# Row maxima of attention on 64 rows of TensorE, in batches of four, with the row of maxima sent in two halves

## The chip, the core and the metric

One NeuronCore of one Trainium2 chip. The metric is the device time of one execution in microseconds (us), the median of several runs.

## What is computed

A transformer block on x of 2048 tokens by 128 channels, in f32: attention with 16 heads of 64, a residual and a layer norm, then a mixture of 8 experts of which the best 2 are taken, a residual and a layer norm. The part around the change is the attention:

```python
latent_kv = x @ w_kv_down
kv = latent_kv @ w_kv_up              # k, v: 16 heads of 64
q = (x @ w_q)
att = jnp.einsum('bqhd,bkhd->bhqk', q, k) * scale
att = jnp.where(causal, att, -jnp.inf)
att = jax.nn.softmax(att, axis=-1)
y = jnp.einsum('bhqk,bkhd->bqhd', att, v)
...
x = _layernorm(x + y @ w_out)
x = _layernorm(x + ffn(x))
```

## The kernel before, in words

**Numbers as pairs.** Most f32 operands are held as a high and a low f16 part, so that a product is several f16 matmuls. Q and K of a pair of heads lie in `pair_qk` (q high, q low, k high, k low). For each head `lay_out` (line 396) copies them by DMA from there into `ops[h]`, four matrices of 128 partitions by 2048: QA (q high twice, in rows 0 to 63 and 64 to 127), KA (k high over k low), QB (q low, and in row 64 the row of maxima), KBS (k high, and a constant in row 64).

**The softmax in two passes.** Scores are made transposed (keys in partitions), so the maximum of a query's row can't be had from them. It is made ahead, a head early. For each tile of 128 queries `t` and chunk of 512 keys `g` up to the diagonal, `("max", h, t, g, i)` in `do_work` (line 511) is one matmul of 128 rows and up to 512 columns into a work bank (line 520); on the diagonal a second one adds the causal mask (line 523). DVE reduces the bank to one number per query (line 986). There are 40 such items a head: 28 of 512 columns and four each of 384, 256 and 128. When all are in, DVE reduces the parts and scales them (lines 1007 and 1009), `("row", h)` transposes them on PE (line 531), DVE copies the result to `max_rows` (line 997), and SP sends it by DMA into row 64 of QB (`max_row`, line 407). For the first head, in the set-up, this is done in two halves of eight tiles.

**The scores.** A head's lower triangle is cut into 36 units (`UNITS`), each up to 512 queries by 128 keys or two blocks that fill that. `score` (line 550) makes two matmuls for each block, KA by QA and KBS by QB (lines 572 and 575), and on the diagonal a mask between them (line 574). ACT takes the exponential (line 832). `pv_hi` (lines 591, 592) multiplies the high part of the probabilities by V, `pv_lo` (line 602) the low part, which DVE (line 1016) or POOL (line 1253) has made by a subtraction; `LO_ON_POOL` says which unit goes where, by `POOL_SHARE`: 30% of the width to POOL outside units 8 to 29, 80% within.

**The order.** All engines walk the same list of steps, one step for each unit, 72 for a pair of heads, `LEAD` steps ahead of the loop over pairs. In step n PE does the scores of unit n+1, the first work item of the step, `pv_hi` of unit n-1, the second item, `pv_lo` of unit n-2, and the rest (`steps_of`, line 606). `pair_work` (line 112) puts the items into steps: the 40 maxima of the other head are spread over steps 8 to 28 of a head by their width, the row is at step 31, the next pair's q and k chunks (`qk`, in the first head of a pair) over steps 11 to 29, v at 8 and 9, the transposes of the heads' outputs (`turn`, in the second head) at 10, 17, 28 and 43. A `qk`, `v` or `turn` item is emptied by ACT and then by DVE (line 940). The items take four work banks in turn (`WORK_BANKS`), and PE waits until an item's bank has been emptied of the item four before it.

**The queues.** SP's queue has, for each pair, the row of the second head, the lay-out of the next pair's first head once that head's scores are made, its row, and the lay-out of the second head. ACT's queue has the next pair's weights (line 825).

After the loop come the output projection, the norms, the gate and the experts; the change only touches two small transposes there (lines 546 and 547).

Of the kernel before, what the change touches and what calls it, by code (L numbers as in the profile page):

```python
# [23 lines left out]
P = 128  # L24
# [36 lines left out]
MAXES = [(t, g) for t in range(NT) for g in range(t // TPC + 1)]  # L61
LEAD = 8
# [5 lines left out]
POOL_SHARE = 30, 80  # L68
# [6 lines left out]
FOR_MAX, FOR_SCORE = 3 * DMA, 2 * DMA  # L75
# [9 lines left out]
def spread(sizes, first, last):  # L85

    widths = [tiles_of(n) for n in range(first, last)]
    out, done = [], 0
    for size in sizes:
        share = (done + size / 2) / sum(sizes) * sum(widths)  # L90
        out.append(next(first + i for i in range(len(widths)) if sum(widths[:i + 1]) >= share))
        done += size
    return out

# [17 lines left out]
def pair_work(last):  # L112

    steps = [[] for _ in range(UB + LEAD)]
    for phase in range(2):
        if last and phase:
            break
        at, head = phase * NU, 1 - phase
        steps[at + V_AT[0]].append(("v", head, 0))
        steps[at + V_AT[1]].append(("v", head, 1))  # L120
        widths = [min(CH, (t + 1) * P - g * CH) for t, g in MAXES]
        for i, ((t, g), n) in enumerate(zip(MAXES, spread(widths, FIRST_MAX, LAST_MAX))):
            steps[at + n].append(("max", head, t, g, i))
        steps[at + MAX_ROW].append(("row", head))
# [4 lines left out]
    else:  # L129
        for i, n in enumerate(spread([CH] * (2 * NCH), FIRST_QK, LAST_QK)):  # L130
            steps[n].append(("qk", "qk"[i // NCH], i % NCH))
# [30 lines left out]

def place(steps, *work):
# [7 lines left out]
BEFORE_ROW = 2  # L171
SET_UP = EARLY + BEFORE_ROW + 6
# [3 lines left out]
SETUP_STEPS = number([[("x", g)] for g in range(NCH)] + _half[0] + _half[1]  # L176
                     + [[("v", 0, 0)], [("v", 0, 1)]] + [[w] for w in _first[:EARLY + BEFORE_ROW] + [("row", 0, 0)] + _first[EARLY + BEFORE_ROW:SET_UP]])
_share = -(-(len(MAXES) - SET_UP) // (LEAD - 1))
LEAD_STEPS = number([(_first[SET_UP + n * _share:SET_UP + (n + 1) * _share] or [("row", 0, 1)]) + _pair[n] for n in range(LEAD)],
                    SETUP_STEPS)  # L180
# [58 lines left out]
def block_kernel(nc, x, w_kv_down, w_kv_up, w_q, w_out, W1, b1, W2, b2, Wg, bg, out):  # L239
    with ExitStack() as ctx:  # L240
# [28 lines left out]
        wg_raw = sb("wg_raw", [EXPERTS, C])  # L269
        wgT = sb("wgT", [P, 2, EXPERTS], F16)  # L270
        bg_bc = sb("bg_bc", [P, EXPERTS])
        b1_raw = sb("b1_raw", [BLOCKS, P])
# [4 lines left out]
        identb = sb("identb", [P, P], BF16)  # L277
        mask_qk = sb("mask_qk", [P, P], BF16)
        mask_kq = sb("mask_kq", [P, P], BF16)
        part_max = sb("part_max", [P, NT, NCH])  # L280
        row_max = sb("row_max", [P, NT])
        neg_max = sb("neg_max", [P, NT], F16)
        max_rows = sb("max_rows", [NT, P], F16)
# [7 lines left out]
        pair_raw = pair_qk[:, :, :].rearrange("p s t -> p (s t)").bitcast(F32)  # L291
        w1_raw = pair_raw[:, 0:BLOCKS * C].rearrange("p (i d) -> p i d", d=C)
# [40 lines left out]
        split_w = sem("split_w")  # L333
        scaled_w = sem("scaled_w")
# [49 lines left out]
        def _(sp):  # L384
# [5 lines left out]
            sp.dma_start(wg_raw[:, :], Wg).then_inc(in_small, DMA)  # L390
            sp.dma_start(b2_sb[:, :], b2).then_inc(in_small, DMA)
            sp.dma_start(b1_raw[:, :], b1.rearrange("e (s p) -> (e s) p", p=P)).then_inc(in_small, DMA)
# [3 lines left out]
            def lay_out(h, max_sem, score_sem, cols=slice(0, T)):  # L396
# [4 lines left out]
                sp.dma_start(ops[h][HD:P, KA, cols], pair_qk[r, 3, cols]).then_inc(max_sem, DMA)  # L401
# [3 lines left out]
            def max_row(h, tiles=slice(0, NT)):  # L405
                n = tiles.stop - tiles.start
                sp.dma_start(ops[h][MROW:MROW + 1, QB, tiles.start * P:tiles.stop * P].rearrange("o (t q) -> o t q", t=n),
                             max_rows[0:n, :]).then_inc(row_in[h], DMA)

            for half in range(2):  # L410
# [4 lines left out]
                lay_out(0, for_max[0] if half else for_max_early, for_score[0] if half else for_score_early,  # L415
                        slice(half * T // 2, (half + 1) * T // 2))
            sp.wait_ge(consts, CONSTS)
            for half, steps in enumerate((SETUP_STEPS, LEAD_STEPS)):
                item = place(steps, "row", 0, half)
                sp.wait_ge(work_free[item.bank], item.turn + 1)  # L420
                max_row(0, slice(half * NT // 2, (half + 1) * NT // 2))
                if half == 0:
                    lay_out(1, for_max[1], for_score[1])

            def pair(p, steps, last):
# [4 lines left out]
                first_head, second_head = at(UB, NU), at(UB, UB + 1)  # L430
                row_b = place(steps, "row", 1)
                row_b_read = at(BODY_BANK[row_b.bank], row_b.turn + 1)
                if not last:
                    row_a = place(steps, "row", 0)
                    row_a_read = at(BODY_BANK[row_a.bank], row_a.turn + 1)
                sp.wait_ge(work_free[row_b.bank], row_b_read)
                max_row(1)
                if last:
                    sp.dma_start(wo_raw, w_out.rearrange("(j p) c -> p j c", p=P)).then_inc(wo_in, DMA)
# [7 lines left out]
                sp.wait_ge(scores, first_head)  # L447
                lay_out(0, for_max[0], for_score[0])
                sp.wait_ge(work_free[row_a.bank], row_a_read)
                max_row(0)  # L450
                sp.wait_ge(scores, second_head)
# [849 lines left out]
```

## Time and profile before

| | us |
|---|---|
| median of 3 runs (879.72 to 882.75) | 882.08 |
| the profiled execution | 880.95 |
| its span, first to last instruction | 879.0 |
| PE busy | 825.7 (94%) |
| DVE busy | 714.8 (81%) |
| ACT busy | 465.4 (53%) |
| POOL busy | 425.3 (48%) |

The profile is of one execution. PE is TensorE's matmuls, PEld its weight loads, which overlap them; a matmul's row lasts from its start to the modelled end of its results, so back-to-back matmuls overlap in the rows and the distance between two starts is what one costs. DVE is VectorE, ACT ScalarE, POOL GpSimd, SP the engine that issues most DMAs. L520 is line 520 of the kernel.

### The profile page before, as it was taken

To read this page: it belongs to the slowest core of one execution; us is meant where nothing else is said; L and a number is where in the kernel's file an instruction comes from. 1 tells how busy PE (TensorE), PEld (TensorE's weight loads), DVE (VectorE), ACT (ScalarE), POOL (GpSimd) and SP (SyncE) were. 2 spreads that over 40 slices of the span, in tenths; PEclk is the share of its full clock that TensorE was granted. 3 is DMA by queue.
4 is the path that set the end of the run, shared out by engine and by line. 5 is a ranking of instruction groups with operands and counts; after the bars stand their busy time and mean duration, and the time that the engine had idled before them with its cause. 6 is when DMAs were issued, how large, how long until landed. Compare 5 with 4: busy or idle time off the path is not lost. (4 is left out here: it accounts for less than half of the span.)

```text
span 879.0 us, 28465 instructions
## 1 busy us (share of the span) xinstructions
PE 825.7 (94%) x11311; PEld 564.0 (64%) x11311; DVE 714.8 (81%) x1506; ACT 465.4 (53%) x814; POOL 425.3 (48%) x409
## 2 busy tenths in 40 slices
PE   6789999999999999999999999999999699789995
PEld 2356767676766666766676667666776475467773
DVE  4989897989898989888888988888989553656678
ACT  4335655565655565556555555555565473324442
POOL 5725464446554645555455545554646371103431
PEclk9999999999999999999999999999999899979998
DMA  4600303030303030303031212211130300000001
GB/s 136 140 11 2 74 2 83 1 74 2 83 1 74 2 83 2 74 6 79 2 73 26 59 20 55 44 40 40 36 64 12 121 3 1 1 1 2 0 0 48
DMA packets 17408, 34.67 MB, mean 39 GB/s; under 512 B 2432, under 2 KB 10016, under 8 KB 17184
## 3 DMA queue, kind: packets, MB, share of 16 engines
q1 hardware_dynamic: 15728, 31.55, 16.0%
q8 instruction: 85, 1.39, 0.6%
q10 hardware_dynamic: 1584, 1.64, 0.6%
q14 instruction: 11, 0.09, 0.0%
HBM read 5.53 MB, written 1.05 MB: 7 GB/s over the span
## 5 line engine op out<-in xcount | busy, mean ns | idle before, releaser
L1253 POOL TENSOR_TENSOR prob_lo<-prob 128x512 f16<-128x512 f32 (+1 forms) x352 | 364.2, 1041 | 325.5 <-ACT prob L832 322.9
L832 ACT ACTIVATE prob<-bank 128x512 f32<-128x512 f32 (+1 forms) x576 | 328.8, 573 | 242.9 <-PE bank L575 236.5
L986 DVE TENSOR_REDUCE part_max<-bank 128x1 f32<-128x512 f32 (+3 forms) x640 | 353.8, 601 | 28.4 <-PE bank L523 23.5
L520 PE MATMUL bank<-ops 128*128 128x512 f16 (+3 forms) x640 | 219.9, 349 | 7.5 <-DVE oT L940 3.1
L572 PE MATMUL bank<-ops 128*128 128x512 f16 (+3 forms) x640 | 222.6, 348 | 1.7 <-DMA ops<-max_rows 1.7
L575 PE MATMUL bank<-ops 96*128 96x512 f16 (+3 forms) x640 | 220.8, 350 | 0.0
L592 PE MATMUL bank<-v_ext,prob 128*128 128x64 f16 x2176 | 211.6, 194 | 0.0
L591 PE MATMUL bank<-v_ext,prob 128*128 128x65 f16 x2176 | 211.3, 193 | 0.1
L1016 DVE TENSOR_TENSOR prob_lo<-prob 128x512 f16<-128x512 f32 x224 | 161.6, 727 | 45.8 <-ACT prob L832 44.3
L591 PEld LDWEIGHTS bank<-v_ext,prob 128*128 128x128 bf16 x2176 | 172.9, 99 | 34.8 <-issue 4.3
L592 PEld LDWEIGHTS bank<-v_ext,prob 128*128 128x128 bf16 x2176 | 156.4, 97 | 33.4 <-issue 0.3
L602 PE MATMUL bank<-v_ext,prob_lo 128*128 128x65 f16 x2176 | 160.0, 194 | 0.2 <-DVE prob_lo L1016 0.2
L602 PEld LDWEIGHTS bank<-v_ext,prob_lo 128*128 128x128 f16 x2176 | 120.5, 98 | 28.8 <-DVE prob_lo L1016 0.4
L520 PEld LDWEIGHTS bank<-ops 128*128 128x128 f16 x640 | 62.8, 98 | 46.9 <-DVE part_max L986 7.6
L1273 POOL TENSOR_TENSOR prob_lo<-prob 128x512 f16<-128x512 f32 x32 | 33.9, 1061 | 102.3 <-ACT prob L887 102.3
L575 PEld LDWEIGHTS bank<-ops 96*128 96x128 f16 x640 | 62.2, 97 | 21.6 <-issue 0.3
L572 PEld LDWEIGHTS bank<-ops 128*128 128x128 f16 x640 | 62.9, 98 | 11.9 <-ACT prob L832 1.4
L822 ACT ACTIVATE pair_qk<-bank 128x512 f16<-128x512 f32 x64 | 38.2, 597 | 57.9 <-PE bank L471 57.7
L887 ACT ACTIVATE prob<-bank,b1T 128x512 f32<-128x512 f32 x64 | 41.0, 684 | 43.5 <-PE bank L471 43.5
L523 PE MATMUL bank<-mask_qk,identb 128*128 128x128 bf16 x256 | 56.1, 219 | 0.0
L574 PE MATMUL bank<-mask_kq,identb 128*128 128x128 bf16 x256 | 56.0, 219 | 0.0
L1170 DVE SCALAR_TENSOR_TENSOR ops<-bank,w_all,ops 128x128 f32 (+1 forms) x128 | 36.0, 344 | 16.8 <-PE bank L471 16.7
(153 smaller groups left out, 1048.7 us busy)
## 6 DMA issues: line engine op xcount, KB each, us to landing
ops<-pair_qk SPq DMA_DIRECT2D x62, 256.0 KB, 5.3
ops<-pair_qk SPq DMA_DIRECT2D x15, 512.0 KB, 4.7
w_cur<-w_all ACTq DMA_DIRECT2D x7, 192.0 KB, 2.2
x_sb<-in_L_attn_x_dram SPq DMA_DIRECT2D x4, 256.0 KB, 4.5
oT<-in_L_attn_w_kv_up_dram SPq DMA_DIRECT2D x1, 1024.0 KB, 8.3
ops<-pair_qk SPq DMA_DIRECT2D x8, 128.0 KB, 3.0
pair_qk<-in_L_ffn_W_dram SPq DMA_DIRECT2D x1, 1024.0 KB, 10.4
out_dram<-ops SPq DMA_DIRECT2D x4, 256.0 KB, 2.3
```

What stands on the lines that cost most here:

```text
L520: last = nc.tensor.matmul(dst[:, 0:n], ops[h][:, QA, t * P:(t + 1) * P], ops[h][:, KA, g * CH:g * CH + n], start=True, stop=not diag)
L523: last = nc.tensor.matmul(dst[:, n - P:n], identb[:, :], mask_qk[:, :], start=False, stop=True)
L572: nc.tensor.matmul(part, ops[h][:, KA, keys], ops[h][:, QA, qs], start=True, stop=False)
L574: nc.tensor.matmul(part[:, 0:P], identb[:, :], mask_kq[:, :], start=False, stop=False)
L575: last = nc.tensor.matmul(part, ops[h][0:KB, KBS, keys], ops[h][0:KB, QB, qs], start=False, stop=True)
L591: nc.tensor.matmul(acc, lhs, v_ext[h][:, kb, 0:VW], start=fresh, stop=False, skip_group_check=True)
L592: nc.tensor.matmul(acc[:, 0:HD], lhs, v_ext[h][:, kb, VW:VX], start=False, stop=False, skip_group_check=True)
L602: last = nc.tensor.matmul(acc_of(c)[:, j, :], prob_lo[:, n % RING, at + (j - j0) * P:at + (j - j0 + 1) * P], v_ext[h][:, kb, 0:VW], start= ...
L832: nc.scalar.activation(prob[:, n % RING, 0:width], score_bank[n % 2][:, 0:width], ACT.Exp).then_inc(exps, 1)
L986: ins = nc.vector.tensor_reduce(part_max[:, t, g:g + 1], src[:, 0:n], AX.X, ALU.max)
L1016: nc.vector.tensor_tensor(prob_lo[:, n % RING, 0:width], src, hi_of(src), ALU.subtract).then_inc(lo_dve, 1)
L1253: nc.gpsimd.tensor_tensor(prob_lo[:, n % RING, 0:width], src, hi_of(src), ALU.subtract).then_inc(lo_pool, 1)
```

## The change

The maxima are made from the high parts alone, on 64 rows. Item i of a head uses rows 0 to 63 if i is even (q high in QA, k high in KA) and rows 64 to 127 if it is odd (the second copy of q high in QA, and a second copy of k high, the twin, that `lay_out` now writes elsewhere). The low half of K in KA now counts as data for the scores. On the diagonal a mask of 128 rows becomes two of 64 rows: one for the queries whose rows lie in that half, and one with the halves of identity and mask swapped.

The order of the 40 items is by chunk of queries, the off-diagonal ones first, then the four on the diagonal, so that they fall into ten batches of four: six of 4 x 512 columns, four on the diagonal. A batch is one step's item (`groups`), at steps 9, 12, ... 36 of a head. The chunks of q and k lie between them (13, 16, ... 34), v at 6 and 7, turns at 13, 19, 31 and 40. The row of maxima goes in two halves, at steps 20 and 39, for every head, and ACT's queue sends it two steps later. `LEAD` is 6. From unit 9 on all low parts are POOL's. The bf16 identity is replaced by the f16 one, and two small transposes at the end become one.

```diff
-MAXES = [(t, g) for t in range(NT) for g in range(t // TPC + 1)]
-LEAD = 8
+MAXES = [tile for c in range(NCH)
+         for tile in [(c * TPC + j, g) for g in range(c) for j in range(TPC)] + [(c * TPC + j, c) for j in (0, 1, 3, 2)]]
+BATCH = 4
+LEAD = 6
-POOL_SHARE = 30, 80
+POOL_SHARE = 30, 100
-FOR_MAX, FOR_SCORE = 3 * DMA, 2 * DMA
-FIRST_MAX, LAST_MAX, MAX_ROW = 8, 29, 31
-FIRST_QK, LAST_QK = 11, 30
-V_AT = (8, 9)
-TURNS = (10, 17, 28, 43)
+FOR_MAX, FOR_SCORE = 3 * DMA, 3 * DMA
+FIRST_MAX, APART = 9, 3
+ROW_AT = (20, 39)
+ROW_COPY = 2
+V_AT = (6, 7)
+QK_AT = (13, 16, 19, 22, 25, 28, 31, 34)
+TURNS = (13, 19, 31, 40)
...
-    _due += tiles_of(_i) * (POOL_SHARE[FIRST_MAX <= _i <= LAST_MAX])
+    _due += tiles_of(_i) * (POOL_SHARE[_i >= FIRST_MAX])
...
-        widths = [min(CH, (t + 1) * P - g * CH) for t, g in MAXES]
-        for i, ((t, g), n) in enumerate(zip(MAXES, spread(widths, FIRST_MAX, LAST_MAX))):
-            steps[at + n].append(("max", head, t, g, i))
-        steps[at + MAX_ROW].append(("row", head))
+        for k, (t, g) in enumerate(MAXES):
+            steps[at + FIRST_MAX + APART * (k // BATCH)].append(("max", head, t, g, k))
+        for half in range(2):
+            steps[at + ROW_AT[half]].append(("row", head, half))
...
+def groups(row):
+
+    out = []
+    for item in row:
+        if item.work[0] == "max" and item.work[4] % BATCH:
+            out[-1].append(item)
+        else:
+            out.append([item])
+    return out
...
+        k_twin = [w1T[:, 1, :], w2T[:, 1, :]]
+        k_twin_first = oT[:, 0, (PAIRS - 1) * T:PAIRS * T]
...
+            sp.wait_ge(consts, 5)
+            for to, src in ((slice(0, HD), slice(HD, P)), (slice(HD, P), slice(0, HD))):
+                sp.dma_start(ident_swap[to, :], ident16[src, :]).then_inc(swapped, DMA)
+                sp.dma_start(mask_swap[to, :], mask_qk[src, :]).then_inc(swapped, DMA)
...
                 sp.dma_start(ops[h][HD:P, QA, cols], pair_qk[r, 0, cols]).then_inc(max_sem, DMA)
-                sp.dma_start(ops[h][HD:P, KA, cols], pair_qk[r, 3, cols]).then_inc(max_sem, DMA)
+                sp.dma_start(twin[HD:P, cols], pair_qk[r, 2, cols]).then_inc(max_sem, DMA)
+                sp.dma_start(ops[h][HD:P, KA, cols], pair_qk[r, 3, cols]).then_inc(score_sem, DMA)
...
-                    last = nc.tensor.matmul(dst[:, 0:n], ops[h][:, QA, t * P:(t + 1) * P],
-                                            ops[h][:, KA, g * CH:g * CH + n], start=True, stop=not diag)
+                    r = slice(HD, P) if i % 2 else slice(0, HD)
+                    keys = ops[h][:, KA, :] if i % 2 == 0 else k_twin_first if is_first(w) else k_twin[h]
+                    last = nc.tensor.matmul(dst[:, 0:n], ops[h][r, QA, t * P:(t + 1) * P], keys[r, g * CH:g * CH + n],
+                                            start=True, stop=not diag)
                     if diag:
-                        last = nc.tensor.matmul(dst[:, n - P:n], identb[:, :], mask_qk[:, :], start=False, stop=True)
+                        nc.tensor.matmul(dst[:, n - P:n], ident16[r, :], mask_qk[r, :], start=False, stop=False)
+                        last = nc.tensor.matmul(dst[:, n - P:n], ident_swap[r, :], mask_swap[r, :], start=False, stop=True)
...
-                        nc.tensor.matmul(part[:, 0:P], identb[:, :], mask_kq[:, :], start=False, stop=False)
+                        nc.tensor.matmul(part[:, 0:P], ident16[:, :], mask_kq[:, :], start=False, stop=False)
...
+                def row_copy(item):
+                    _, h, half = item.work
+                    act.wait_ge(work_free[item.bank], whole[item.bank] + (item.turn + 1))
+                    act.dma_start(ops[h][MROW:MROW + 1, QB, half * T // 2:(half + 1) * T // 2].rearrange("o (t q) -> o t q", t=NT // 2),
+                                  max_rows[:, :]).then_inc(row_in[h], DMA)
+
                 for i, row in enumerate(rows):
+                    for item in rows[i - ROW_COPY] if i >= ROW_COPY else []:
+                        if item.work[0] == "row" and not is_first(item.work):
+                            row_copy(item)
                     n = first + i
                     if n + 1 < end:
                         exp(n + 1, u)
```

## Rows read from the trace of the kernel before

**Rows 1.** The page's first part: busy us, share of the span, instructions.

```profile
PE 825.7 (94%) x11311; PEld 564.0 (64%) x11311; DVE 714.8 (81%) x1506; ACT 465.4 (53%) x814; POOL 425.3 (48%) x409
```

**Rows 2.** Busy times by stretch: us; PE, PEld, DVE, ACT, POOL; clock; DMA share, GB/s.

```profile
349.60:435.40 85.80, 84.72 (x1259) 58.40 (x1258) 75.66 (x147) 49.74 (x88) 45.60 (x45) 1.00 0.19 41
...
521.30:607.10 85.80, 84.72 (x1260) 58.37 (x1259) 75.69 (x147) 49.74 (x88) 45.63 (x45) 1.00 0.19 41
...
399.00:402.00 3.00, 3.00 (x70) 2.73 (x67) 1.93 (x6) 2.22 (x5) 1.15 (x1) 1.00 1.00 210
```

**Rows 3.** Timeline of PE's matmuls: start us, us, instruction; idle before and releaser.

```profile
332.50 0.19 PE L591 MATMUL bank<-v_ext,prob 128*128 128x65 f16 x1
...
332.75 0.38 PE L469 MATMUL bank<-xT,w_cur 128*128 128x512 f16 x1
...
333.39 0.29 PE L602 MATMUL bank<-v_ext,prob_lo 128*128 128x65 f16 x4
...
333.73 0.38 PE L575 MATMUL bank<-ops 96*128 96x512 f16 x1
333.95 0.38 PE L520 MATMUL bank<-ops 128*128 128x512 f16 x1
334.17 0.22 PE L523 MATMUL bank<-mask_qk,identb 128*128 128x128 bf16 x1
334.22 0.19 PE L591 MATMUL bank<-v_ext,prob 128*128 128x65 f16 x1
...
366.08 0.28 PE L520 MATMUL bank<-ops 128*128 128x256 f16 x1 [0.44 <-DVE oT L940]
```

**Rows 4.** Who waited for whom, PE: us in total, times, longest.

```profile
PE bank L520 <- DVE oT L940: 3.1, 7, 0.4
PE bank L520 <- DVE part_max L986: 2.7, 10, 0.6
```

**Rows 5.** Timeline of PE's matmuls around two visits to other shapes.

```profile
435.12 0.38 PE L575 MATMUL bank<-ops 96*128 96x512 f16 x1
435.43 0.22 PE L531 MATMUL bank<-ident,neg_max 128*16 128x128 f16 x1
435.58 0.20 PE L591 MATMUL bank<-v_ext,prob 128*128 128x65 f16 x1
...
729.79 0.27 PE L575 MATMUL bank<-ops 96*128 96x256 f16 x1
729.99 0.22 PE L546 MATMUL bank<-ident,wg_raw 8*128 8x8 f32 x1
730.08 0.21 PE L547 MATMUL bank<-ident,b_raw 16*128 16x16 f32 x1
730.22 0.20 PE L591 MATMUL bank<-v_ext,prob 128*128 128x65 f16 x1
```

**Rows 6.** Timeline of SP's queue: the issue of a row of maxima.

```profile
390.94 0.56 SPq L407 DMA_DIRECT2D ops<-max_rows  x1
```

**Rows 7.** ACT's DMA of the loop: ns min, median, max; then us to landing.

```profile
L825 ACTq DMA_DIRECT2D w_cur<-w_all x7: 492/493/550, 58.8 to 575.6; - x7
...
DMA to landing us min/median/max: 2.2/2.2/3.2
```

**Rows 8.** Who waited for whom, SP's queue: us in total, times, longest.

```profile
SPq L414 <- DVE pair_qk L940: 15.9, 4, 13.4
```

**Rows 9.** Groups by line and shape: busy us, mean ns, idle before, releaser.

```profile
L1016 DVE TENSOR_TENSOR prob_lo<-prob 128x512 f16<-128x512 f32 x208 | 149.8, 726 | 40.7 <-ACT prob L832 39.1
L940 DVE SCALAR_TENSOR_TENSOR pair_qk<-bank,pair_qk 128x512 f16<-128x512 f32 x64 | 43.6, 684 | 4.7 <-ACT pair_qk L822 4.7
```

**Rows 10.** Timeline of DVE and of POOL in the head without qk.

```profile
376.80 4.47 DVE L986 TENSOR_REDUCE part_max<-bank 128x1 f32<-128x512 f32 x8
...
376.96 3.23 POOL L1253 TENSOR_TENSOR prob_lo<-prob 128x512 f16<-128x512 f32 x3 [0.74 <-ACT prob L832]
```

More of the change, by code:

```diff
@@ L129, in pair_work @@
     else:
-        for i, n in enumerate(spread([CH] * (2 * NCH), FIRST_QK, LAST_QK)):
+        for i, n in enumerate(QK_AT):
             steps[n].append(("qk", "qk"[i // NCH], i % NCH))
@@ L160, in number, with is_first @@
     return out
+def groups(row):
[6 more added lines that the diff above has]
+    return out
+MID = next(i for i in range(NU) if UNITS[i][0] == NCH // 2)
+def is_first(w):
+    return w[-1] == "first"
 def place(steps, *work):
@@ L176 @@
 SETUP_STEPS = number([[("x", g)] for g in range(NCH)] + _half[0] + _half[1]
[L177 to L180, printed above, removed]
+                     + [[("v", 0, 0)], [("v", 0, 1)]] + [[w] for w in _first[:EARLY + BEFORE_ROW] + [("row", 0, 0, "first")] + _first[EARLY + BEFORE_ROW:SET_UP]])
+_lead = [_first[SET_UP + n * BATCH:SET_UP + (n + 1) * BATCH] for n in range(LEAD)]
+_lead[(len(MAXES) - SET_UP) // BATCH + 1] = [("row", 0, 1, "first")]
+LEAD_STEPS = number([_lead[n] + _pair[n] for n in range(LEAD)], SETUP_STEPS)
 BODY_STEPS = number([_pair[n] + (_pair[n - UB] if n >= UB else []) for n in range(LEAD, UB + LEAD)],
@@ L428, in at @@
                     return p * per + off if isinstance(p, int) else sp.snap(p * per + off)
[L430 to L437, printed above, removed]
                 if last:
+                    row = place(steps, "row", 1, 0)
+                    sp.wait_ge(work_free[row.bank], at(BODY_BANK[row.bank], row.turn + 1))
                     sp.dma_start(wo_raw, w_out.rearrange("(j p) c -> p j c", p=P)).then_inc(wo_in, DMA)
@@ L445, in pair @@
                     return
[L447 to L451, printed above, removed]
-                lay_out(1, for_max[1], for_score[1])
+                qk = place(steps, "qk", "k", NCH - 1)
+                sp.wait_ge(work_free[qk.bank], at(BODY_BANK[qk.bank], qk.turn + 1))
+                sp.wait_ge(scores, at(UB, NU))
+                lay_out(0, for_max[0], for_score[0], k_twin[0])
+                sp.wait_ge(scores, at(UB, UB))
+                lay_out(1, for_max[1], for_score[1], k_twin[1])
             with sp.Fori(0, PAIRS - 1) as p:
@@ L561, in score @@
                         pe.wait_ge(for_score[h], (p + nxt + 1) * FOR_SCORE)
-                    more = (nxt + 1) * DMA + (DMA if h == 0 and nxt else 0)
-                    pe.wait_ge(row_in[h], (p * DMA if isinstance(p, int) else base(pe, p, DMA)) + more)
-                elif n == next(i for i in range(NU) if UNITS[i][0] == NCH // 2):
-                    if p == 0:
+                    pe.wait_ge(row_in[h], (2 * (p + nxt) + 1) * DMA)
+                elif n % NU == MID:
+                    if p + n // NU == 0:
                         pe.wait_ge(for_score[0], FOR_SCORE)
-                    pe.wait_ge(row_in[0], base(pe, p, DMA) + 2 * DMA)
+                    pe.wait_ge(row_in[h], (2 * (p + n // UB) + 2) * DMA)
                 for kb, j, at in parts:
@@ L617, in steps_of @@
                         score(n + 1, p, u)
-                    for item in row[:1]:
+                    row = groups(row)
+                    for item in (item for group in row[:1] for item in group):
                         do_work(whole, item, pair_of(item.work, n))
@@ L621, in steps_of @@
                         pv_hi(n - PV_LAG, u, a)
-                    for item in row[1:2]:
+                    for item in (item for group in row[1:2] for item in group):
                         do_work(whole, item, pair_of(item.work, n))
@@ L625, in steps_of @@
                         pv_lo(n - LAG, l)
-                    for item in row[2:]:
+                    for item in (item for group in row[2:] for item in group):
                         do_work(whole, item, pair_of(item.work, n))
@@ L1043, in steps_of @@
                         w = item.work
-                        ahead = w[0] in ("max", "row") and (w[1] == 0 or n >= UB)
+                        ahead = w[0] in ("max", "row") and not is_first(w) and (w[1] == 0 or n >= UB)
                         do_work(s, k, whole, item, p + 1 if ahead else p)
```

87 lines of the change are left out of this document (40 added, 47 removed).

## The prediction

> **What bounds the kernel now.** I read the page's busy shares first: PE 94%, DVE 81% [rows 1]. A share is a mean over stages, so next come the busy times by stretch: the loop over pairs of heads repeats every 85.8 us, PE is busy for 84.7 of them, and its granted clock there is 1.00, the upper level, 2.4 GHz [rows 2]. Seven such periods and their like at either end are some 690 of the 879 us, so what a pair costs PE decides. DVE is at 75.7 of 85.8, ACT at 49.7, POOL at 45.6.
>
> A PE row's duration includes the time after streaming, so I price PE by pitch, from one start to the next. Three 512-column matmuls take 0.64 us, other neighbours 0.22 each; I take 0.216. A 128-column mask takes 0.055, a probability-times-value matmul 0.031 (eight in 0.25) [rows 3]; 384, 256 and 128 columns are scaled to 0.163, 0.11 and 0.057. A head has 28 blocks of 512 columns and four each of 384, 256 and 128: one pass over them is 6.05 + 1.32 = 7.37 us. Three passes (one for maxima, two for scores) and 32 masks are 23.9 us, 408 value matmuls 12.5. A pair is twice that plus 24 qk matmuls (5.2), 96 for v (3.0), 16 turns (estimated at 1.8) and two rows (0.5): 83.3 us. The period is 85.8, so PE loses about 2.5 us a pair to waits, partly hidden in the durations. The table of waits names the largest: maxima (L520) wait for DVE to empty a work bank [rows 4].
>
> **The change part by part, against the profiled 880.95 us.**
>
> *Two maxima at once.* The maxima drop the low half of K, so 64 rows are enough, and even and odd ones take different halves of the array and different banks. No row shows two matmuls streaming together. Bounds for four full ones: 4 x 0.216 = 0.864 us if they go one after the other, as in every row, and 2 x 0.216 = 0.432 if the halves are independent. I take the second, because the two share neither rows, weights nor bank; the first stays as a rival. A head's 40 maxima are ten batches: six full ones and four on the diagonal. The first head's run in the set-up, where they wait for DVE anyway, so I count 15 heads: 90 full batches save 90 x 0.432 = **38.9 us**.
>
> *Diagonal batches.* Before: 0.547 us for the four widths and 4 x 0.056 for masks, 0.771. After, each has two masks in its own half, all in program order: 0.547 + 8 x 0.056 = 0.995, less three places where an item's last mask runs beside the next item's matmul, 0.168: 0.827. 60 x 0.056 = **+3.4 us**. If the halves ran free of program order a batch would be 1,152 columns, 0.48 us, 17 us saved in all: the other end. The Trainium skill, "TensorE: Matmul & The Clock Gate", section "The mechanism", says that matmuls start and end in program order while weight loads may be pulled ahead; by it the figure is the 0.827, and no row here shows two halves.
>
> *Going in and out of the half-height shape.* The kernel before has visits to other shapes. L531 loads 16 weight columns: the 512-column matmul ahead of it starts at 435.12 and streams for 0.216, L531 starts at 435.43 and streams 0.055, and the next matmul starts at 435.58: 0.46 us where 0.27 would do, so 0.19 a visit. The line names no wait. L546 and L547 use 8 and 16 rows: 256 columns from 729.79 end at 729.90, the next start is 729.99, and after the second one (730.08) the stream resumes at 730.22, some 0.1 on either side [rows 5]. Both agree on 0.187. Bounds: nothing, as with the 96-row L575 that runs at full pace [rows 3], and 0.25. I take 0.187, the rows whose shape changes being nearest. 150 visits and six for the first head: 156 x 0.187 = **+29.2 us**. The Trainium skill, "TensorEngine Tiling (Array Packing)", section "Key Properties", says that changing the tiling mode, not just the tile, drains the engine. That speaks against this change, and the 0.187 agrees with it.
>
> *Rows in halves.* 17 row transposes become 32: 15 x (0.187 + 0.056) = **+3.6 us**, with some 0.6 us more DVE each (reduce, scale, copy), off the path. The DMA moves from SP, where it takes 0.56 us to issue [rows 6], to ACT, where the one DMA of the loop takes 0.49 [rows 7]: about 1 us a head on an engine busy for 58% of the loop [rows 2], ahead of an exp that has about a step in hand. Without that cover: 30 x 0.5 = 15 us. ACT also waits there for DVE's copy, with the exps queued behind it; two steps, some 2 us, are given for that. SP loses these waits, so its lay-outs no longer queue behind a row.
>
> *DVE and POOL.* From unit 9 on all low parts go to POOL: by the plan's sum 60 of a pair's 72 units, where it was 44. DVE sheds 16 x 0.726 = 11.6 us a pair [rows 9], falling to about 65. POOL goes from 45.6 by width (29,184 columns over 20,992) to 63. In the 27 units from 9 on, 25 whole and two half ones, POOL needs 26 x 1.08 (three in 3.23 us [rows 10]) = 28.1 us. PE there, in the head without qk: 25 x 0.80 for scores and values, 0.9 for the half ones, 0.6 for masks, nine batches (six of 0.62, three of 1.01: 6.8), 1.5 for turns and a row, 29.8. So POOL fits, with little room.
>
> *Waits.* With DVE relieved, I take half of the 2.5 us a pair as gone: 1.3 x 8 = **-10.4 us**; the ends are nothing (or worse, a rival) and -20.
>
> *Costed at nothing:* the fourth matrix of the lay-out, 256 KB more a head (the twin of K takes the third place that the low half of K had, so the maxima's data land when they did, and the scores' have most of a head's time); the four swaps at the start (SP waits 13.4 us for pair_qk after them [rows 8]; with that cover gone, 2 us once); the f16 identity in the score mask (same shape and columns); one small transpose less; the lead of six steps, which moves work without adding any.
>
> Sum: -38.9 + 3.4 + 29.2 + 3.6 - 10.4 = -13.1, so 867.9 for the profiled run. Its time is 1.1 us under the median, 882.08: **869 us**.
>
> **Rivals.** (1) *The shape costs little:* at 0.06 a visit PE saves another 20 us, 849, and in the head without qk PE's 28.7 then nearly meets POOL's 28.1, so POOL bounds what is left. For it: L575's full pace. Against: rows 5. (2) *Batches wait for banks; slower.* A batch takes all four work banks; its fourth matmul needs the bank of the item before it, a qk or turn chunk that DVE empties last, in 0.68 us [rows 9], or of the previous batch's last maximum. PE holds while it waits, and scores stand behind. One such wait today is 0.44 us, for a turn [rows 3]. From 0.09 us a batch on, the gain is gone (13.1 / 150); at 0.2, with no waits relieved, 869 + 30 + 10 = 909. Against: three steps are 3.0 to 3.7 us of PE, while four reduces at 0.55 (eight in 4.4 us [rows 10]) and a low part or two are 2.2 to 3.4. "TensorEngine Tiling (Array Packing)" of the Trainium skill, section "PSUM Bottleneck", says that tiling speeds TensorE but not the emptying of PSUM; the trace agrees that this margin is thin, with DVE at 88% of the loop. (3) *The halves don't overlap:* the change doesn't do what it says; 38.9 back and 60 x 0.168 = 10 more: 918. (4) *The second half's row comes late:* it is copied at step 41, while the lay-out that starts with the head fills the DMA engines, 1.00 in the last of [rows 2]; scores need it at step 45. A wait of 1 to 2 us in 15 heads: 884 to 899. Against: the ACT queue's DMA lands in 2.2 to 3.2 us [rows 7].
>
> **How the numbers follow.** Forecast 0.50, rivals 0.18, 0.17, 0.08, 0.07. The forecast's own range is 855 to 883 (0.12 to 0.25 a visit; waits from none to all relieved). The range takes in rival 1 down to 839 (part of the diagonal overlap with it), rival 4, and rival 2 up to 0.17 a batch (905); above it lie rival 3 and half of rival 2, 0.16, below it 0.03. A measurement here can tell 0.3%, 2.6 us, from no change. Faster: forecast 0.44, rival 1, a little of rival 2: 0.63; same 0.08; slower 0.29.
>
> **What would show it.** The four maxima of a full batch start as two pairs, the second 0.216 us behind the first, and the whole visit is about 0.62 us; four starts 0.216 apart are rival 3. The first start after a batch lies 0.09 us behind the end of its streaming; less is rival 1. A diagonal batch lasts about 0.83 plus 0.19. PE's waits of the maxima for DVE below 5.8 us [rows 4] confirm the relief; 30 and more are rival 2. The first score of a head's third chunk waiting for the row's DMA is rival 4. POOL should be busy for some 63 us a pair with nobody waiting for it, and the period should be about 84.2 us. If the period is right but a visit does not cost 0.187, two errors have cancelled.

## The result and the profile after

| | before | after |
|---|---|---|
| median, us (lowest to highest) | 880.9 (879.63 to 882.75) | 847.43 (844.07 to 851.74) |
| profiled execution, us (its span) | 880.95 (879.0) | 844.07 (842.2) |
| last exp of the attention starts at, us of the span | 731.41 | 698.31 |

The ratio is 0.9618 [0.9594, 0.9641]. The change took 33.5 us off the median, where the forecast took 13.1: the sign was right and 847 lies in the range, but the gain was 2.6 times the forecast.

Read in the order of the prediction, the page's first part for the changed kernel (busy us, share of the span, instructions) answers to [rows 1]:

```profile
PE 804.2 (95%) x11581; PEld 518.4 (62%) x11581; DVE 657.6 (78%) x1423; ACT 468.9 (56%) x814; POOL 539.8 (64%) x536
```

PE is still the busiest; DVE is busy for 57 us less and POOL for 115 us more. Next, busy times by stretch (columns as in [rows 2]), over one pair of heads:

```profile
376.78:459.25 82.47, 81.89 (x1298) 52.72 (x1295) 68.83 (x137) 50.19 (x88) 59.81 (x61) 1.00 0.23 49
```

The period is 82.47 us. It was 85.80 [rows 2] and was forecast at 84.2, so a pair gained twice what was expected. PE fills 81.9 of it at the upper level of the clock, as before; DVE is down 6.8 us a pair, POOL up 14.2 (forecast 63 us, measured 59.8).

The timeline of PE's matmuls in the changed kernel (start us, us, instruction) around a **full batch** of four maxima. L537 is the maximum; the rows with `w2T` are the upper half of the array, those with `ops` alone the lower:

```profile
390.38 0.38 PE L590 MATMUL bank<-ops 96*128 96x512 f16 x1
390.69 0.39 PE L537 MATMUL bank<-ops 64*128 64x512 f16 x1
390.69 0.39 PE L537 MATMUL bank<-w2T,ops 64*128 64x512 f16 x1
390.92 0.38 PE L537 MATMUL bank<-ops 64*128 64x512 f16 x1
390.92 0.38 PE L537 MATMUL bank<-w2T,ops 64*128 64x512 f16 x1
391.23 0.20 PE L606 MATMUL bank<-v_ext,prob 128*128 128x65 f16 x1
```

Two and two start in the same hundredth of a microsecond, the second pair 0.23 behind the first. L590 streams until 390.38 + 0.216 = 390.60, the first pair starts 0.09 later, and the stream resumes at 391.23: 0.63 us for a visit forecast at 0.62. Of it 0.44 is streaming and 0.19 the way in and out.

The same view around a **diagonal batch** (L540 and L541 are the two masks of an item). In the program every item's two masks stand right behind its own L537, before the next item:

```profile
387.43 0.38 PE L590 MATMUL bank<-ops 96*128 96x512 f16 x1
387.74 0.23 PE L537 MATMUL bank<-ops 64*128 64x128 f16 x1
387.75 0.28 PE L537 MATMUL bank<-w2T,ops 64*128 64x256 f16 x1
387.81 0.22 PE L540 MATMUL bank<-mask_qk,ident 64*128 64x128 bf16 x1
387.87 0.22 PE L541 MATMUL bank<-mask_swap,ident_swap 64*128 64x128 bf16 x1
387.87 0.22 PE L540 MATMUL bank<-mask_qk,ident 64*128 64x128 bf16 x1
387.92 0.38 PE L537 MATMUL bank<-ops 64*128 64x512 f16 x1
387.93 0.22 PE L541 MATMUL bank<-mask_swap,ident_swap 64*128 64x128 bf16 x1
387.99 0.32 PE L537 MATMUL bank<-w2T,ops 64*128 64x384 f16 x1
...
388.35 0.20 PE L606 MATMUL bank<-v_ext,prob 128*128 128x65 f16 x1
```

The upper half's 256 columns start at 387.75, 0.01 behind the lower half's 128 and ahead of the lower item's two masks (387.81, 387.87), which stand before them in the program. Each half runs its own list. The visit lasts from 387.43 + 0.216 = 387.65 to 388.35, 0.70 us, of which 0.51 is streaming; the forecast was 0.83 + 0.19 = 1.02.

This holds for matmuls that are ready. A wait stands in PE's one program and holds both halves. In the timeline of all engines for another full batch, whose first two matmuls started at 361.45, the third (lower half) takes the bank of a `turn` item, which DVE empties until 361.81, and the fourth (upper half) that of a row, emptied by 361.07:

```profile
360.86 0.21 DVE L1025 COPY max_rows<-bank 8x128 f16<-8x128 f16 x1 [0.25 <-PE bank L547]
361.12 0.69 DVE L969 SCALAR_TENSOR_TENSOR oT<-bank,oT 128x512 f32 x1
...
361.86 0.39 PE L537 MATMUL bank<-ops 64*128 64x512 f16 x1
361.87 0.39 PE L537 MATMUL bank<-w1T,ops 64*128 64x512 f16 x1
```

The fourth's bank was empty and its half free from about 361.67 on, yet it started 0.01 behind the third. In 14 of the loop's 90 full batches the third is late, by 0.05 to 0.2 us, and in none does the fourth start ahead of it.

Who waited for whom: two rows of PE's and one of DVE's (total us, times, longest), against [rows 4]:

```profile
PE bank L537 <- DVE part_max L1015: 1.6, 5, 0.6
PE bank L587 <- DMA ops<-max_rows: 1.5, 1, 1.5
```

```profile
DVE part_max L1015 <- PE bank L537: 41.6, 68, 1.5
```

The maxima's two waits for DVE, 5.8 us in [rows 4], are down to some 2; now DVE waits for PE. The one wait for a row's DMA is 1.5 us in the whole run.

**Where the 33.1 us up to the last exp came from.** I cut the attention at the start of every 36th exp, one cut a head. The first exp starts 1.3 us later than before (38.58 for 37.28). The first head takes 49.99 for 56.65 (-6.7), the fourteen in the middle together 574.3 for 596.4 (-22.1; most of those with qk 43.34 for 45.1, those without 39.13 for 40.73), the last one 35.44 for 41.04 (-5.6). The two ends bring 6.7 - 1.3 + 5.6 = 11 us, of which the forecast's terms hold under 2. For the last, this was the timeline of PE before; L543 transposes the expert weights:

```profile
692.87 0.38 PE L575 MATMUL bank<-ops 96*128 96x512 f16 x1
699.97 1.09 PE L543 MATMUL bank<-ident,pair_qk 128*128 128x128 f32 x4 [6.72 <-DMA pair_qk<-in_L_ffn_W_dram]
```

and in the same view after, where the line is L559:

```profile
666.97 0.20 PE L607 MATMUL bank<-v_ext,prob 128*128 128x64 f16 x1
667.01 0.63 PE L559 MATMUL bank<-ident,pair_qk 128*128 128x128 f32 x4
```

A wait of 6.72 us for the expert weights' DMA is gone. In the last pair SP sends those weights behind the second head's row of maxima. In the changed kernel ACT's queue sends the row, and SP waits only until DVE has copied the first half's row, made at step 20 where the whole row was made at step 31; so the two DMAs leave earlier. The second in the timeline of SP for the changed kernel:

```profile
649.36 4.45 SPq L457 DMA_DIRECT2D pair_qk<-in_L_ffn_W_dram  x1
```

Before, it left at 689.45. The part of the kernel behind the attention runs the same code; from the last exp to the end it took 143.9 us in both profiled runs of the changed kernel and 146.3 to 148.6 in the ten other profiled kernels of this study, along with a granted clock of 0.78 or 0.79 in one 30 us stretch where those show 0.67 to 0.73. Why it is shorter is open. It is 4 us of the profiled difference of 36.9, and a difference of that size between the changed kernel and a variant below can lie there.

### The profile page after: what moved, and what is told of

It is laid out like the page before. It is cut to its first block, busy times and chain, and to the rows that moved or that the text cites. A ratio compares the mean times of both kernels' runs of the same rounds, so it can differ in the third digit from the quotient of the medians.

```text
span 842.2 us, 29216 instructions
## 1 busy us (share of the span) xinstructions
PE 804.2 (95%) x11581; PEld 518.4 (62%) x11581; DVE 657.6 (78%) x1423; ACT 468.9 (56%) x814; POOL 539.8 (64%) x536
## 4 chain that ended last, share of the span: by engine, by line
PE 82%; DVE 8%; issue 2%; POOL 2%; ACT 1%; DMA 1%; DVEq 0%; POOLq 0%; ACTq 0%
PE bank L590 13%; PE bank L587 13%; PE bank L606 9%; PE bank L537 9%; PE bank L607 7%; PE bank L617 7%; PE bank L483 6%; PE bank L485 6%; PE bank L484 6%; DVE part_max L1015 3%; PE bank L552 2%; POOL prob_lo L1280 2%; PE bank L589 1%; ACT prob L850 1%; DVE ops L1197 1%
## 5 line engine op out<-in xcount | busy, mean ns | idle before, releaser
L1280 POOL TENSOR_TENSOR prob_lo<-prob 128x512 f16<-128x512 f32 (+1 forms) x480 | 478.4, 1017 | 181.4 <-ACT prob L850 178.8
L587 PE MATMUL bank<-ops 128*128 128x512 f16 (+3 forms) x640 | 222.6, 348 | 1.9 <-DMA ops<-max_rows 1.5
L590 PE MATMUL bank<-ops 96*128 96x512 f16 (+3 forms) x640 | 221.1, 350 | 0.0
L606 PE MATMUL bank<-v_ext,prob 128*128 128x65 f16 x2176 | 213.4, 194 | 1.5 <-ACT prob L850 0.7
L606 PEld LDWEIGHTS bank<-v_ext,prob 128*128 128x128 bf16 x2176 | 165.9, 99 | 74.7 <-issue 21.8
L617 PEld LDWEIGHTS bank<-v_ext,prob_lo 128*128 128x128 f16 x2176 | 105.4, 97 | 1.3 <-POOL prob_lo L1280 1.3
L537 PE MATMUL bank<-ops 64*128 64x512 f16 (+1 forms) x320 | 98.6, 359 | 1.9 <-DVE part_max L1015 1.4
L1300 POOL TENSOR_TENSOR prob_lo<-prob 128x512 f16<-128x512 f32 x32 | 34.4, 1076 | 95.9 <-ACT prob L916 95.9
L1043 DVE TENSOR_TENSOR prob_lo<-prob 128x512 f16<-128x512 f32 x96 | 68.6, 721 | 6.5 <-ACT prob L850 6.5
L590 PEld LDWEIGHTS bank<-ops 96*128 96x128 f16 x640 | 62.2, 97 | 12.9 <-issue 0.4
L587 PEld LDWEIGHTS bank<-ops 128*128 128x128 f16 x640 | 63.0, 98 | 3.3 <-issue 1.8
L537 PEld LDWEIGHTS bank<-ops 64*128 64x128 f16 x320 | 24.0, 94 | 63.0 <-issue 53.0
L589 PE MATMUL bank<-mask_kq,ident 128*128 128x128 bf16 x256 | 56.2, 220 | 0.0
L969 DVE SCALAR_TENSOR_TENSOR pair_qk<-bank,pair_qk 128x512 f16<-128x512 f32 x64 | 43.5, 682 | 11.0 <-ACT pair_qk L840 10.7
L483 PE MATMUL bank<-w2T,prob 128*128 128x128 f16 x256 | 46.3, 224 | 2.3 <-DVE prob_lo L1129 1.9
```

The lines of the kernel that those rows point to most:

```text
L483: nc.tensor.matmul(dst, stat_hi, mov_hi, start=start, stop=False)
L537: last = nc.tensor.matmul(dst[:, 0:n], ops[h][r, QA, t * P:(t + 1) * P], keys[r, g * CH:g * CH + n], start=True, stop=not diag)
L587: nc.tensor.matmul(part, ops[h][:, KA, keys], ops[h][:, QA, qs], start=True, stop=False)
L589: nc.tensor.matmul(part[:, 0:P], ident16[:, :], mask_kq[:, :], start=False, stop=False)
L590: last = nc.tensor.matmul(part, ops[h][0:KB, KBS, keys], ops[h][0:KB, QB, qs], start=False, stop=True)
L606: nc.tensor.matmul(acc, lhs, v_ext[h][:, kb, 0:VW], start=fresh, stop=False, skip_group_check=True)
```

## The experiments

After the result I held this theory: the halves run free of program order, a visit costs the 0.19 us as forecast, and the rest is the expert weights' wait and the first head. Rivals: the schedule and DVE's relief gain more than the halves do; a visit costs less than 0.19; only the order of the items matters.

**All maxima on one half.** The changed kernel, but every maximum is computed on the lower rows, so that two can't stream at once.

```
-                    r = slice(HD, P) if i % 2 else slice(0, HD)
-                    keys = ops[h][:, KA, :] if i % 2 == 0 else k_twin_first if is_first(w) else k_twin[h]
+                    r = slice(0, HD)
+                    keys = ops[h][:, KA, :]
```

> The changed kernel with every maximum in the lower half of the array, so nothing can run beside anything; the batches, the visits and all the rest stay. My theory (the halves run at the same time, and on the diagonal free of program order): a full batch goes from 0.43 to 0.86 us of streaming, a diagonal one from 0.51 to 0.99, so 90 x 0.43 + 60 x 0.48 = 68 us over the changed kernel's 847, about 915, slower than the kernel before. If the gain were the schedule's and not the halves': within a few us of 847. If only full batches overlapped: 847 + 39 = 886.

Measured: 907.88 us (902.97 to 909.79), ratio 1.0282 [1.0239, 1.0324]. A full batch in its timeline of PE:

```profile
358.95 0.38 PE L590 MATMUL bank<-ops 96*128 96x512 f16 x1
359.26 1.03 PE L537 MATMUL bank<-ops 64*128 64x512 f16 x4
360.23 0.20 PE L606 MATMUL bank<-v_ext,prob 128*128 128x65 f16 x1
```

The median batch, first start to the next instruction, is 0.97 us for 0.54 in the changed kernel, a diagonal one 1.09 for 0.61. Over 90 and 60 batches that is 68 us. By the means it is 64 (0.97 for 0.57 and 1.09 for 0.63), as some batches of the changed kernel wait for a bank and none of these does; 60.5 arrive. Without the overlap, half height is slower than before by 27 us.

**The new schedule with full-height maxima.** The changed kernel's order, lead, POOL share and row in halves, but 128 rows and one mask as before, and K's low half loaded for the maxima again.

```
-                    r = slice(HD, P) if i % 2 else slice(0, HD)
...
+                    r = slice(0, P)
+                    keys = ops[h][:, KA, :]
...
-                        nc.tensor.matmul(dst[:, n - P:n], ident16[r, :], mask_qk[r, :], start=False, stop=False)
-                        last = nc.tensor.matmul(dst[:, n - P:n], ident_swap[r, :], mask_swap[r, :], start=False, stop=True)
+                        last = nc.tensor.matmul(dst[:, n - P:n], ident16[:, :], mask_qk[:, :], start=False, stop=True)
```

> The changed kernel's whole schedule, but maxima on all 128 rows as before (high and low part of K, one mask of 128 rows, no twin): no half shapes. My theory: per pair 12 x (0.864 - 0.634) + 8 x (0.771 - 0.70) = 3.3 us back, some 25 us in all, so about 872: what remains of the gain, some 9 us, is the schedule's (the expert weights sent earlier, the first head). Rival, the halves are all of the gain: 881 or a little more, for the rows in halves.

Measured: 869.93 us (867.89 to 870.86), ratio 0.9859 [0.9833, 0.9885]. Busy times over one of its pairs:

```profile
347.33:432.38 85.05, 84.59 (x1266) 57.97 (x1263) 67.89 (x137) 50.17 (x89) 59.81 (x61) 1.00 0.19 41
```

Everything but the halves, DVE's relief included, gives 11 us, but its period is 85.05, only 0.75 less than before: most of the 11 is at the two ends (first head 52.5, last 35.4). On top of it the halves give the other 22.5 us, and nearly all that the period gained: 2.58 of 3.33.

**Twice the visits.** Groups of two instead of four, so each batch becomes two visits with other work between.

```
-        if item.work[0] == "max" and item.work[4] % BATCH:
+        if item.work[0] == "max" and item.work[4] % 2:
```

> Each batch of four split into two visits of two, the second one after the value matmuls: twice the changes of shape, the same matmuls. If a visit costs 0.187 us as I priced it: 150 more, 28 us, 875. If the shape were cheap (0.06): 9 us, 856. Beyond 0.25 a visit: 885.

Measured: 876.99 us (873.2 to 880.6 over ten runs), ratio 0.9941 [0.9919, 0.9964]. One batch in its timeline of PE:

```profile
344.34 0.38 PE L590 MATMUL bank<-ops 96*128 96x512 f16 x1
344.66 0.39 PE L537 MATMUL bank<-ops 64*128 64x512 f16 x1
344.66 0.39 PE L537 MATMUL bank<-w2T,ops 64*128 64x512 f16 x1
344.98 0.20 PE L606 MATMUL bank<-v_ext,prob 128*128 128x65 f16 x1
...
345.21 0.19 PE L607 MATMUL bank<-v_ext,prob 128*128 128x64 f16 x1
345.34 0.39 PE L537 MATMUL bank<-ops 64*128 64x512 f16 x1
345.34 0.39 PE L537 MATMUL bank<-w2T,ops 64*128 64x512 f16 x1
345.66 0.30 PE L617 MATMUL bank<-v_ext,prob_lo 128*128 128x65 f16 x4
```

344.56 (the end of L590's streaming) to 344.98 is 0.42, of which 0.22 is one pair's streaming: 0.2 for the shape, once more at 345.34. In time: 876.99 - 847.43 = 29.6 us for some 153 more visits, 0.19 each. The heads agree: 1.9 us more for ten more visits (45.24 for 43.34, 41.10 for 39.13). Rival 1 falls.

**Same-half neighbours in the program.** Full batches ordered lower, lower, upper, upper; diagonal ones as they were.

```
-                    r = slice(HD, P) if i % 2 else slice(0, HD)
-                    keys = ops[h][:, KA, :] if i % 2 == 0 else k_twin_first if is_first(w) else k_twin[h]
+                    lower = i % 2 if diag else i % BATCH // 2
+                    r = slice(HD, P) if lower else slice(0, HD)
+                    keys = ops[h][:, KA, :] if not lower else k_twin_first if is_first(w) else k_twin[h]
```

(the name notwithstanding, `lower` is 1 for the upper rows)

> In full batches the order of halves is lower, lower, upper, upper instead of lower, upper, lower, upper; diagonal ones as they were. If the halves run free of program order: the third matmul starts with the first, 847 stays. If a matmul can't start before the one ahead of it in the program: 3 x 0.216 in place of 2 x 0.216, 90 x 0.216 = 19 us more, 866.

Measured: 853.22 us (852.45 to 854.09), ratio 0.9674 [0.9652, 0.9696], between the two numbers. Two batches in its timeline of PE:

```profile
320.58 0.60 PE L538 MATMUL bank<-ops 64*128 64x512 f16 x2
320.86 0.60 PE L538 MATMUL bank<-w2T,ops 64*128 64x512 f16 x2
321.40 0.20 PE L607 MATMUL bank<-v_ext,prob 128*128 128x65 f16 x1
...
436.49 0.39 PE L538 MATMUL bank<-ops 64*128 64x512 f16 x1
436.50 0.39 PE L538 MATMUL bank<-w1T,ops 64*128 64x512 f16 x1
436.72 0.38 PE L538 MATMUL bank<-ops 64*128 64x512 f16 x1
436.73 0.38 PE L538 MATMUL bank<-w1T,ops 64*128 64x512 f16 x1
```

In the second the matmul that stands third in the program starts 0.01 us behind the one that stands first. 69 of 93 full batches are like it, at 0.54 us: free of program order, on full batches too. In 14 the third waits for its bank, as at 320.86. The fourth then streams behind it on the same half, where in the changed kernel it streams beside it, and the batch takes 0.82 or 0.95 us for 0.60 or 0.74 there. Over the 14 that is 3 us, and the middle heads are 2.4 us longer together (576.7 for 574.3). The rest of the 6 us lies outside them: this profile's part behind the attention is 4.6 us longer (148.5 for 143.9).

**POOL's share as before.** The changed kernel with the share of low parts that POOL had.

```
-POOL_SHARE = 30, 100
+POOL_SHARE = 30, 80
...
-    _due += tiles_of(_i) * (POOL_SHARE[_i >= FIRST_MAX])
+    _due += tiles_of(_i) * (POOL_SHARE[8 <= _i <= 29])
```

> The changed kernel with the low parts divided between POOL and DVE as in the kernel before (80% on POOL in units 8 to 29, 30% outside). DVE gets 16 x 0.6 us a pair back and stands at some 78 of 82.6 us. My prediction's step (relief of DVE is worth 10 us): about 857. What the trace of the changed kernel suggests (worth little): 848 to 851. If DVE becomes the bound: beyond 860.

Measured: 878.93 us (875.11 to 883.48), ratio 0.9958 [0.9926, 0.9989]: 31.5 us lost. That is the third of the expectations, beyond 860; the changed kernel's trace had suggested the second. Busy times over a pair, and two of PE's waits in the whole run:

```profile
393.49:480.47 86.98, 84.01 (x1298) 53.14 (x1295) 77.00 (x154) 50.56 (x88) 45.02 (x44) 1.00 0.22 46
```

```profile
PE bank L547 <- DVE neg_max L1036: 8.8, 8, 1.2
PE bank L537 <- DVE oT L969: 8.6, 14, 0.9
```

This is rival 2. With 77.0 of 86.98 us on DVE the batches find their banks full: the 90 full ones take 0.70 us in the mean for 0.57 in the changed kernel, the 60 diagonal ones 0.87 for 0.63, 26 us in all. The relief of DVE is no bonus of a few us beside the halves; without it the period is longer than before. The Trainium skill, "TensorEngine Tiling (Array Packing)", section "PSUM Bottleneck", says that tiling speeds TensorE and not the emptying of PSUM; the trace agrees, and with DVE's old load that took back 31.5 of 33.5 us.

**The expert weights' queue, in the kernel before.** The two DMAs of the last pair are put ahead of SP's wait for the second head's row; the DMA of `w_out` stays behind it.

```
-                sp.wait_ge(work_free[row_b.bank], row_b_read)
-                max_row(1)
                 if last:
-                    sp.dma_start(wo_raw, w_out.rearrange("(j p) c -> p j c", p=P)).then_inc(wo_in, DMA)
                     sp.wait_ge(for_max[1], PAIRS * FOR_MAX)
...
+                sp.wait_ge(work_free[row_b.bank], row_b_read)
+                max_row(1)
+                if last:
+                    sp.dma_start(wo_raw, w_out.rearrange("(j p) c -> p j c", p=P)).then_inc(wo_in, DMA)
```

> The kernel before, with one thing moved: for the last pair SP sends the expert weights' two DMAs ahead of the last row of maxima instead of behind it, so they no longer wait for that row. If the last head's 5.6 us are this wait (PE waited 6.7 us once for these weights): 881 - 5.6 = 875 to 876. If they come from the order of steps: 881.

Measured: 873.87 us (869.6 to 875.19), ratio 0.9889 [0.9854, 0.9923]. The last head falls from 41.04 to 33.83 us, and the line that waited 6.72 us waits for nothing:

```profile
694.16 0.60 PE L544 MATMUL bank<-ident,pair_qk 128*128 128x128 f32 x4
```

That is 7.2 us, more than the 5.6 of the changed kernel, whose last head has other steps. So the last head's 5.6 us come from SP's queue and not from the array.

**The set-up, in the kernel before.** Four more maxima ahead of the first scores, and the second row later.

```
-SET_UP = EARLY + BEFORE_ROW + 6
+SET_UP = EARLY + BEFORE_ROW + 10
...
-... or [("row", 0, 1)]) + _pair[n] for n in range(LEAD)],
+... or [("row", 0, 1)] * (n == LEAD - 1)) + _pair[n] for n in range(LEAD)],
```

> The kernel before, with 24 instead of 20 of the first head's maxima in the set-up, as in the changed kernel, and the second half's row at the same step, so that its maxima end two steps ahead of it. If the first head's gain is the row that PE waited 3.2 us for: 877 to 878. If it is the whole lead: 874 to 875. If it is the halves or POOL: 881.

Measured: 879.42 us (878.39 to 882.5 over ten runs), ratio 0.9975 [0.9961, 0.9989]. The first head falls from 56.65 to 53.89, but a 2.2 us wait of the row transpose for DVE stays. The two edits together bring 2 to 3 us in the medians; which of them does is not told apart. The 2.8 us of this one first head are about what two profiles of the changed kernel differ by (50.0 and 52.7, below). What brings the rest of the first head's gain is not settled.

**A row transpose at full width.** The changed kernel, the transpose of a half's maxima given 128 weight columns, the ones behind its eight being other or zero values that nobody reads.

```
-        neg_max = sb("neg_max", [P, NT], F16)
+        neg_max = sb("neg_max", [P, NT // 2 + P], F16)
...
-                    last = nc.tensor.transpose(dst[0:NT // 2, 0:P // 2].bitcast(F16), neg_max[:, tiles], ident16[:, :])
+                    last = nc.tensor.transpose(dst[:, 0:P // 2].bitcast(F16), neg_max[:, half * NT // 2:half * NT // 2 + P], ident16[:, :])
...
+            nc.vector.memset(neg_max[:, :], 0.0)
```

> The changed kernel with the row's transpose on 128 weight columns instead of 8 (the 120 others hold zeros or the other half's maxima and go to rows of the bank that nobody reads): its shape is then that of its neighbours. If going in and out of a shape costs 0.187 us at each of the 32 transposes: 6 us less, about 841. If the cost is the wait and the weight load, not the shape: 847 stays.

Measured: 843.54 us (841.11 to 847.77), ratio 0.9544 [0.9523, 0.9565], 3.9 us under the changed kernel, of the 6 expected, and the fastest kernel here. A row in the changed kernel's timeline of PE, then one in this kernel's:

```profile
400.89 0.38 PE L590 MATMUL bank<-ops 96*128 96x512 f16 x1
401.20 0.22 PE L547 MATMUL bank<-ident,neg_max 128*8 128x128 f16 x1
401.35 0.20 PE L606 MATMUL bank<-v_ext,prob 128*128 128x65 f16 x1
```

```profile
401.85 0.38 PE L590 MATMUL bank<-ops 96*128 96x512 f16 x1
402.07 0.22 PE L547 MATMUL bank<-ident,neg_max 128*128 128x128 f16 x1
402.13 0.19 PE L606 MATMUL bank<-v_ext,prob 128*128 128x65 f16 x1
```

0.46 us from L590's start to L606's without its 0.216 leaves 0.24; in the wide form 0.28 leaves 0.06, the transpose's own columns. The narrow weights cost 0.18 us, as [rows 5] had it, and eight columns padded to 128 cost nothing. Only 15 of the 32 rows show the whole of it; the others wait for DVE's scaling and save only the way out (mean 0.58 to 0.45 us). That sums to 4 us, but the middle heads of the two profiles differ by 1.5 us together (572.8 for 574.3), as other waits grow: PE's for DVE's `heads_out` come to 4.6 us for 0.8. The price of the shape is shown; that all of the 3.9 us is this price is not.

**The same, with more of the early low parts on POOL** (`POOL_SHARE` 60, 100 for 30, 100).

> The wide row, and of units 0 to 8 60% instead of 30% of the low parts on POOL. In those units DVE still makes most low parts, and there the second half's row waits for DVE's scaling, 0.2 to 0.3 us in half of the rows. If DVE is what is late there: 3 to 4 us under the wide row's 843.5, about 840. If POOL, slower per unit, is then late for PE's low-part matmuls: 845 or more.

Measured: 846.59 us (844.08 to 847.78), ratio 0.9597 [0.9567, 0.9627]: no better than without it, and the two intervals overlap. The changed kernel took 848.72 on this chip. The heads (43.16 and 39.05 for 43.25 and 39.04) show no difference worth the name. The wait that this was to shorten grew instead: PE's waits for DVE's scaling of a row come to 6.9 us, for 1.9 with the wide row alone. The scaling of the second half's row, 0.17 us there, takes 0.43 to 0.88 us here, with POOL at a low part beside it.

**The changed kernel once more**, unaltered.

> The changed kernel itself, unaltered, beside the one above on the same chip: 847, with the ready diagonal batches at 0.61 us and the ready full ones at 0.54 us from their first start to the next instruction's, as in its first profile.

Measured: 848.72 us (847.12 to 849.69), ratio 0.9632 [0.9607, 0.9656]. The middle heads repeat to 0.01 us (43.34 or 43.35, 39.13); the first took 52.74 this time for 49.99. The first head's gain is therefore 4 to 7 us, not a fixed number.

## Why the prediction was right or wrong, step by step

- **Two maxima at once**, -38.9: held. A full batch streams in 0.44 us for 0.432, so 90 x (0.864 - 0.44) = 38.2 us. Rival 3 fell; one half alone costs 60.5 us.
- **Diagonal batches**, +3.4: **this is the step that failed.** I had both ends, 0.827 us for program order and 0.48 for halves that run free of it, and took the first on the strength of a rule, having said that no row shows two halves. Measured 0.51: 60 x (0.51 - 0.771) = -15.7 us, 19 us from the forecast. The Trainium skill, "TensorE: Matmul & The Clock Gate", section "The mechanism", says that matmuls start and end in program order; the trace differs (387.75 ahead of 387.81, and the third matmul 0.01 us behind the first in the order lower, lower, upper, upper), and the measurement decides: among matmuls that are ready, order holds within a half, not between two halves.
- **In and out of the shape**, +29.2: held, by the timeline (0.09 in, 0.09 out) and by doubling the visits (0.19). "TensorEngine Tiling (Array Packing)" of the Trainium skill, section "Key Properties", says that a change of mode drains the engine; that agrees with this 0.19.
- **Rows in halves**, +3.6: the price of the shape held (0.18 at each of 15 transposes that wait for nothing). What the kernel gets back without it lies between the 1.5 us of the middle heads and the 3.9 of the medians.
- **The queues**, nothing: half wrong. ACT's share was right: its DMA takes 0.66 us to issue (timeline at 402.33), that of the second half leaves 4.4 us or more ahead of the exp of the first score that needs it, and one wait of 1.5 us is all that is left of rival 4. But of SP I wrote only that its lay-outs no longer queue behind a row. I did not follow that to the last pair, where the expert weights stand in the same queue and a 6.72 us wait of PE hung on them: 5.6 us missed.
- **DVE, POOL and waits**, -10.4: what was given as a small gain is a condition. POOL fits, with 59.8 us a pair and a single wait of 0.8 us for it. Measured visits and rows account for 12 x (0.634 - 0.864) + 8 x (0.70 - 0.771) + 0.5 = -2.8 of the 3.3 us that a pair gained, so the waits gave some 0.5 a pair, 4 us in all. The size is under half of the forecast. In the new schedule at full height it was 0.75 + 0.5, some 1.2 a pair for the 1.3 forecast; with the halves some batches wait for a bank (means of 0.57 and 0.63 for 0.54 and 0.61 without a wait), which takes 0.5 a pair. DVE's busy time fell by 6.8 us a pair and not by 11.6. Leaving DVE with its old load costs 31.5 us, 26 of them in the batches, or 0.18 for each of 150: near the 0.2 that rival 2 reckoned with. The sum that spoke against rival 2 was too low: four reduces at 0.55 and one or two low parts at 0.726 are 2.9 to 3.7 us, no less than PE's 3.0 to 3.7.
- **The first head**, six visits counted and otherwise nothing: 4 to 7 us gained, missed. More maxima in the set-up and a later row brought 2 to 3 us in the kernel before; the rest is open.

The sum with the measured terms: -38.2 - 15.7 + 29.2 + 3.6 - 4 - 5.6 - 3.7 (the first head as profiled: 6.7 without the 1.3 by which its first exp is later, and without the 1.7 of its own ten batches, which the terms hold) = -34.4, against 33.1 up to the last exp. The rest is in the middle: seven steady pairs at 3.36 us would give 23.5, and the fourteen heads gave 22.1, the last pair with less than the others (38.05 for 38.90). The misses didn't cancel: the diagonal batches, the queue and the first head all missed gains, and only the waits were put too high.

## What to carry to other kernels

Price work on half of the array as its columns by half, item lists of the two halves apart as long as their banks are free, plus one measured price for each change of shape (0.19 us here), and batch it until that price is small against what is saved. Follow every queue that a step leaves to its last user, as the largest gain at the end of this kernel was a DMA that merely stood behind a row. Before a faster engine is counted, ask whether its consumer can empty it: here the halves without DVE's relief gain 2 us, the relief and the rest of the schedule without the halves 11, and all together 33.5.

## What the runs showed of the hardware that was not expected

- The two 64-row halves each run their own list: program order between them is not kept (387.75 ahead of 387.81). A wait for a bank holds up both, though (361.86 and 361.87).
- A weight matrix of eight columns costs the change of shape twice, 0.18 us; widened to 128 columns it costs its 0.06 us of streaming.
- DVE's scaling of half a row of maxima took 0.17 us in the 15 cases of the changed kernel's loop in which POOL was not at work when it began, and 0.86 to 1.06 in the 15 in which it was. With more early low parts on POOL the short ones became 0.43 to 0.88 us. Why is open.
- In the set-up the granted clock of 28 to 46 us from the start was 0.50 to 0.59 in all eight profiled runs with half-height maxima, and 0.81 to 0.91 in the four with full-height ones; in the 8 us ahead of that it was 0.99 or 1.00 in each, with PE busy for 5.8 to 6.6 of them. This is the row of the changed kernel:

```profile
28.00:46.00 18.00, 15.88 (x63) 5.34 (x63) 16.96 (x32) 1.82 (x4) 13.42 (x7) 0.50 0.59 125
```

0.50 of the upper level is the lower one, 1.2 GHz. What the halves save there is small: the first head took 49.5 to 52.7 us in the six profiles in which whole batches overlap, and 52.5 in the new schedule at full height. No run changes the clock alone, so the cause is not shown. From 100 to 600 us, in the loop, the mean clock is 1.00 in all of them.
